# Order of set-up, of the leftover batches and of the last stores in a two-layer conditioned kernel

## The diff under test

U's chunk 0 is used ahead of the norm, W is loaded by ScalarE's queue, W is turned ahead of the styles on VectorE, W's squares come later, and x of batches 1 and 2 is loaded later among and behind the chunks. In the first step of the loop next_h(3) and late_h(0) come right behind the first tile, and add_rank(3) behind the third. The copy of x1 of a batch is split from its scaling, the additions to the leftover batches come later in each step, with a buffer of their own for the turned output of batch 1. The last eight stores are issued by two queues, four each.

```diff
...
         late_x1 = slots[2][:, NT, :]
-        late_z = u_rows[:, 0:TB * RUN].rearrange("p (n k) -> p n k", k=RUN)
+        late_z = [u_rows[:, 0:TB * RUN].rearrange("p (n k) -> p n k", k=RUN),
+                  xt_early[0][:, :, :].rearrange("p c s -> p (c s)").rearrange("p (n k) -> p n k", k=RUN)]
         late_stack = [part[:, :, :].rearrange("p c k -> p (c k)") for part in (vt_hi, vt_lo)]
...
                 step(b, last=b == B - 1)
+
+        def store_half(eng, b, m, some_quads):
+            part = slice(m * TB // 2, (m + 1) * TB // 2)
+            eng.wait_ge(end_step, END_OPS * (m + 2))
+            for a in some_quads:
+                eng.dma_start(out_v[b][a][:, part, :], z_blocks[b % 2][quads[a], part, :])\
+                    .then_inc(out_stored[b % 2], 16)
...
             eng.dma_start(cond_rows[:, :], cond).then_inc(cond_loaded, 16)
-            for a in range(QUADS):
-                eng.dma_start(affine_rows[quads[a], :, :], affine_v[a]).then_inc(affine_loaded, 16)
-            for a in range(QUADS):
-                eng.dma_start(w_blocks[quads[a], :, :], w_v[a]).then_inc(weight_loaded, 16)
-            eng.wait_ge(affine_loaded, 16 * QUADS)
+            eng.dma_start(affine_rows, affine_v).then_inc(affine_loaded, 16)
             load_x(0)
+            eng.wait_ge(weight_loaded, 16 * QUADS)
             for q in range(CHUNKS):
                 load_dec(q)
-                if q == 2:
+                if q == 4:
                     load_x(1)
-            for b in range(EARLY, EARLY + 4):
+            eng.wait_ge(dec_loaded[(CHUNKS - 2) % DEC_BUFS][MT - 1], 16 * ((CHUNKS - 2) // DEC_BUFS + 1))
+            load_x(EARLY)
+            eng.wait_ge(xt_turned, CT * 2)
+            load_x(EARLY + 1)
+            for b in range(EARLY + 2, EARLY + 4):
                 eng.wait_ge(xt_turned, CT * (b - 1))
...
+                    for m in range(2):
+                        store_half(eng, b, m, (0, 1))
...
         def _(eng):
+            for a in range(QUADS):
+                eng.dma_start(w_blocks[quads[a], :, :], w_v[a]).then_inc(weight_loaded, 16)
             eng.dma_start(col_rows[0:CT, :].rearrange("c (a j) -> c a j", a=QUADS),
...
                           bias.rearrange("(a c j) -> c a j", a=QUADS, c=CT)).then_inc(cols_loaded, 16)
-            eng.wait_ge(v_zeroed, 1)
...
             eng.activation(cols[:, :], h_ps[:, MT * B:MT * B + 2 * CT], ACT.Identity).then_inc(small_kept, 1)
-            eng.dma_start(dec_last[:, :, :], dec_v[:, :, C * K:(C + 1) * K]).then_inc(last_loaded, 16)
...
+            eng.wait_ge(v_zeroed, 1)
+            for g in range(4):
+                eng.dma_start(v_raw[g * GR:g * GR + K, :], v_mat).then_inc(v_loaded, 16)
+            eng.dma_start(dec_last[:, :, :], dec_v[:, :, C * K:(C + 1) * K]).then_inc(last_loaded, 16)
...
-            def split_x1(b, c0):
-                n = b - EARLY
...
             def scale_y(b, t):
...
-            keep_w(0)
-            keep_w(1)
...
-            for c in range(2, CT):
+            for c in range(CT):
+                keep_w(c)
+            split_early_x(0, 0)
+            eng.wait_ge(bdec_zeroed, 1)
+            for g in range(4):
+                eng.dma_start(bdec_last[:, g, 0:K], b_dec[C * K:(C + 1) * K].rearrange("(a k) -> a k", a=1))\
+                    .then_inc(bdec_last_loaded, 16)
+            for c in range(1, CT):
+                split_early_x(0, c)
+            keep_rows(0)
+            for c in range(CT):
                 square_w(c)
-            for c in range(CT):
-                split_early_x(0, c)
+            keep_rows(1)
+            eng.wait_ge(v_ordered, 1)
+            eng.activation(v_stat[:, :], v_perm[:, :], ACT.Identity).then_inc(v_hi_done, 1)
             eng.wait_ge(norm_step, 1)
             eng.activation(inv[:, :, :], var[:, :, :], ACT.Sqrt).then_inc(root_ready, 1)
-            keep_rows(0)
-            eng.wait_ge(v_ordered, 1)
-            eng.activation(v_stat[:, :], v_perm[:, :], ACT.Identity).then_inc(v_hi_done, 1)
             keep_early_y(0, 0)
-            keep_rows(1)
+            keep_early_y(0, 1)
+            keep_rows(2)
             eng.wait_ge(v_turned, 1)
...
             last.then_inc(vt_hi_done, 1)
-            keep_early_y(0, 1)
+            for a in range(QUADS):
+                eng.dma_start(bdec_col[quads[a], :, :], bdec_v[a]).then_inc(bdec_loaded, 16)
             keep_early_y(0, 2)
-            keep_rows(2)
+            keep_rows(3)
+            keep_early_y(0, 3)
+            keep_rows(4)
             for c in range(CT):
                 split_early_x(1, c)
-            keep_early_y(0, 3)
-            keep_rows(3)
+            keep_rows(5)
+            keep_early_y(1, 0)
             eng.wait_ge(va_done, 1)
...
                 last.then_inc(va_hi_done, 1)
-            keep_rows(4)
-            keep_rows(5)
-            keep_early_y(1, 0)
+            keep_rows(6)
             keep_early_y(1, 1)
-            keep_rows(6)
-            keep_early_y(1, 2)
             keep_rows(7)
             copy_xt(EARLY, 0)
+            keep_early_y(1, 2)
             keep_early_y(1, 3)
...
             stack_h(EARLY)
-            for c0 in range(0, CT, 2):
-                split_x1(EARLY, c0)
+
+            def keep_x1(b, c0):
+                n = b - EARLY
+                eng.wait_ge(x1_done, CT * n + c0 + 2)
+                if n == 0:
+                    eng.wait_ge(xm_lo_done, CT * b + c0 + 2)
+                if n >= 2:
+                    eng.wait_ge(z_ready, NT * (n - 2) + c0 + 2)
+                eng.activation(x1t[b % 2][:, c0:c0 + 2, :], xt_ps[:, c0:c0 + 2, :], ACT.Identity).then_inc(x1_kept, 2)
+
+            def split_one(b, c):
+                eng.wait_ge(x1_done, CT * (b - EARLY) + c + 1)
+                eng.activation(xm_hi[b % 2][:, c, :], xt_ps[:, c, :], ACT.Identity,
+                               scale=s_tab[:, c, b:b + 1]).then_inc(xm_hi_done, 1)
+
+            for c in range(CT):
+                split_one(EARLY, c)
+            keep_x1(EARLY, 0)
+            keep_x1(EARLY, 2)
             stack_h(EARLY + 1)
...
                 scale_y(b, 0)
+                if b == EARLY:
+                    scale_y(b, 1)
                 if not last:
-                    split_x1(b + 1, 0)
-                    scale_y(b, 1)
-                    split_x1(b + 1, 2)
+                    for c0 in range(0, CT, 2):
+                        keep_x1(b + 1, c0)
+                        split_one(b + 1, c0)
+                        split_one(b + 1, c0 + 1)
+                        if c0 == 0 and b > EARLY:
+                            scale_y(b, 1)
                     if stack_in(b) is not None:
...
                         .then_inc(half_scaled, 1)
+                for m in range(2):
+                    store_half(eng, b, m, (2, 3))
...
+            turn_w(0)
+            turn_w(1)
+            turn_w(2)
+            split_w(0)
+            turn_w(3)
+            split_w(1)
             eng.wait_ge(small_kept, 1)
...
                                      ALU.mult, ALU.add).then_inc(s_ready, 1)
-            eng.wait_ge(s_ready, 1)
-            eng.tensor_tensor(style_sq[:, :, :], s_tab[:, :, :], s_tab[:, :, :], ALU.mult).then_inc(s_squared, 1)
-
-            turn_w(0)
...
-            turn_w(3)
+            turn_x(0, 0)
             split_w(2)
-            turn_x(0, 0)
+            turn_x(0, 1)
             split_w(3)
-            for c in range(1, CT):
+            split_early_x(0, 0)
+            for c in range(2, CT):
                 turn_x(0, c)
...
             split_early_x(0, CT - 1)
+            eng.wait_ge(s_ready, 1)
+            eng.tensor_tensor(style_sq[:, :, :], s_tab[:, :, :], s_tab[:, :, :], ALU.mult).then_inc(s_squared, 1)
...
                     .broadcast_to([P, ranks, CT, B]), ALU.add).then_inc(u_kept, 1)
-            for c in range(CT):
+            stack_h(EARLY)
+            turn_x(EARLY + 1, 0)
+            for c in range(CT):
+                split_x1(EARLY, c)
+            for c in range(1, CT):
                 turn_x(EARLY + 1, c)
-            stack_h(EARLY)
-            for c in range(CT):
-                split_x1(EARLY, c)
             stack_h(EARLY + 1)
...
                         turn_x(b + 2, c)
-                if tile_in(b - 1) is not None:
-                    turn_late_z(tile_in(b - 1))
                 if b > EARLY:
...
                     split_x1(b + 1, 3)
-                    if i is not None:
-                        add_late_x(i)
+                if tile_in(b - 1) is not None:
+                    turn_late_z(tile_in(b - 1))
                 turn_z(b, 0)
...
                 turn_z(b, 1)
+                if i is not None:
+                    add_late_x(i)
                 if b + 2 < B:
...
                     add_x1(b - 1, 3)
+                if tile_in(b - 1) is not None:
+                    add_late(tile_in(b - 1))
                 clip(b, 0)
...
                     return
-                if tile_in(b) is not None:
```

(59 more changed lines are left out.)

## What the kernel has to compute

```python
# layer 0: a low-rank matrix of each batch
U = (cond @ W_dec + b_dec).reshape(16, 513, 30)
param = einsum('bik,kj->bij', U, V)                # V: 30 x 512
x1 = x + (einsum('bsd,bde->bse', x, param[:, :-1]) + param[:, -1:])
# layer 1: a modulated linear map
styles = cond @ (affine_w / 16).T + affine_b       # 16 x 512
ws = weight[None] * styles[:, None, :]
dcoefs = rsqrt(sum(ws * ws, axis=2) + 1e-8)
y = einsum('blc,oc->blo', x1 * styles[:, None, :], weight) * dcoefs[:, None, :]
out = x1 + clip(y + bias, -256, 256)
```

## The kernel as it stood

| | before |
|---|---|
| median time | 292.87 us |
| the profiled execution | 293.86 us, span 292.1 us |
| PE busy | 262.7 us, 90% |
| ACT, DVE, POOL busy | 190.1, 176.2, 119.3 us |
| HBM read and written | 34.44 and 16.78 MB |

### One profiled run, no edit

The page is one execution under the profiler, slowest core; times in us unless marked ns, Lnnn a source line. Parts: engine busy times, 40 slices in busy tenths (PEclk is TensorE's granted clock), DMA queues, the critical chain, the costliest instruction groups (busy, mean ns, idle before and its releaser), DMA issues.

```text
span 292.1 us, 4571 instructions
## 1 busy us (share of the span) xinstructions
PE 262.7 (90%) x1627; PEld 196.5 (67%) x1627; DVE 176.2 (60%) x323; ACT 190.1 (65%) x303; POOL 119.3 (41%) x134
## 2 busy tenths in 40 slices
PE   0989999957958999999999999997999999999990
PEld 0885663614735776778787777685878787878880
DVE  0195242101577397959697858859778887662542
ACT  2185345510269798778787879785878788797430
POOL 4100000003000437566675744764657575556640
PEclk9995999985997999999999999999999999999997
DMA  7999999999724607584939390998583915074555
GB/s 167 227 344 384 247 348 360 383 317 217 152 70 75 144 1 162 128 182 108 205 95 221 104 233 17 222 223 186 143 169 111 203 41 144 2 205 99 131 145 144
DMA packets 79915, 51.52 MB, mean 176 GB/s; under 512 B 3468, under 2 KB 79772, under 8 KB 79892
## 3 DMA queue, kind: packets, MB, share of 16 engines
q1 hardware_dynamic: 78816, 50.88, 68.9%
q10 hardware_dynamic: 1076, 0.34, 0.7%
HBM read 34.44 MB, written 16.78 MB: 175 GB/s over the span
## 4 chain that ended last, share of the span: by engine, by line
PE 72%; DMA 8%; DVE 6%; ACT 5%; SPq 3%; issue 2%; POOLq 0%; POOL 0%; ACTq 0%; DVEq 0%
PE y_ps L817 16%; PE y_ps L818 15%; PE y_ps L819 15%; DMA dec<-in_L_cond_W_dec_dram 5%; PE h_ps L765 4%; PE y_ps L757 4%; PE xt_ps L788 4%; PE xt_ps L817 2%; PE xt_ps L819 2%; PE xt_ps L818 2%; DMA y<-in_L_cond_affine_w_dram 2%; PE r_ps L854 2%; DMA out_dram<-u_rows 1%; SPq L251 1%; ACT xm_hi L358 1%
## 5 line engine op out<-in xcount | busy, mean ns | idle before, releaser
L817 PE MATMUL y_ps<-xm_hi,w_hi 128*128 128x512 f32 (+1 forms) x224 | 89.8, 401 | 0.2 <-DVE xm_lo L486 0.2
L818 PE MATMUL y_ps<-xm_lo,w_hi 128*128 128x512 f32 (+1 forms) x224 | 87.9, 393 | 0.0
L819 PE MATMUL y_ps<-xm_hi,w_lo 128*128 128x512 f32 (+1 forms) x224 | 87.3, 390 | 0.0
L697 POOL TENSOR_TENSOR y<-y,x1t 128x512 f32<-128x512 f32 x54 | 69.9, 1294 | 8.0
L486 DVE SCALAR_TENSOR_TENSOR xm_lo<-xt_ps,s_tab,xm_hi 128x512 fp32r<-128x512 f32 x56 | 40.8, 746 | 43.5 <-ACT xm_hi L358 43.5
L368 ACT ACTIVATE y<-y_ps,cols,d_tab 128x512 f32<-128x512 f32 x55 | 42.6, 778 | 36.3 <-PE y_ps L819 34.0
L691 POOL TENSOR_SCALAR y<-y 128x512 f32<-128x512 f32 x54 | 33.1, 614 | 75.1 <-ACT y L368 75.1
L817 PEld LDWEIGHTS y_ps<-xm_hi,w_hi 128*128 128x128 f32 x224 | 42.3, 189 | 12.8 <-ACT y L368 2.5
L819 PEld LDWEIGHTS y_ps<-xm_hi,w_lo 128*128 128x128 f32 x224 | 42.2, 189 | 9.4
L818 PEld LDWEIGHTS y_ps<-xm_lo,w_hi 128*128 128x128 f32 x224 | 42.3, 189 | 8.3
L475 DVE STREAM_TRANSPOSE dec<-x_blocks 128x512 f32<-128x512 f32 x56 | 34.8, 679 | 18.2 <-DMA x_blocks<-in_x_dram 17.9
(11 more groups left out here) (116 smaller groups left out, 259.9 us busy)
## 6 DMA issues: line engine op xcount, KB each, us to landing
x_blocks<-in_x_dram SPq DMA_DIRECT2D x64, 256.0 KB, 4.7
dec<-in_L_cond_W_dec_dram SPq DMA_DIRECT2D x16, 960.0 KB, 11.3
out_dram<-z_blocks SPq DMA_DIRECT2D x52, 256.0 KB, 3.8
out_dram<-u_rows SPq DMA_DIRECT2D x8, 256.0 KB, 4.5
z_blocks<-in_L_cond_weight_dram SPq DMA_DIRECT2D x4, 256.0 KB, 6.0
out_dram<-z_blocks SPq DMA_DIRECT2D x8, 128.0 KB, 2.2
y<-in_L_cond_affine_w_dram SPq DMA_DIRECT2D x4, 128.0 KB, 3.1
z_blocks<-in_L_cond_V_dram ACTq DMA_DIRECT2D x4, 60.0 KB, 3.0
```

The lines of the kernel that those rows point to most:

```text
L697: eng.tensor_tensor(y[:, t, :], y[:, t, :], x1t[b % 2][:, t, :], ALU.add).then_inc(z_ready, 1)
L817: eng.matmul(bank[:, cols], w_hi[:, c, out_cols], xm_hi[b % 2][:, c, cols], start=c == 0, stop=False)
L818: eng.matmul(bank[:, cols], w_hi[:, c, out_cols], xm_lo[b % 2][:, c, cols], start=False, stop=False)
L819: last = eng.matmul(bank[:, cols], w_lo[:, c, out_cols], xm_hi[b % 2][:, c, cols], start=False, stop=c == CT - 1)
```

## Forecast, written ahead of the run

TensorE was taken to set the pace from about 97 us, set-up being a race between W_dec chunks and TensorE. Gains of 9 + 1.3 + 1.5 + 1.5 = 13.3 us took 292.87 to 279.5 us, range 275 to 286.

## Measured

The kernel now needs 0.93% less time.

The median went from 292.87 to 290.09 us (13 executions each; 288.67 to 292.29 after): ratio 0.9907, 95% interval 0.9877 to 0.9936, so about 2.7 us faster by the ratio (2.8 by the medians), where 13.4 were forecast. The profiled execution took 291.59 us, 1.5 us more than the median, span 289.8 us; PE busy 259.6 us, ACT 190.1, DVE 176.1, POOL 119.5.

The account below looks back on a forecast made before the run.

Parts of the forecast that it names:

- Set-up, forecast 9 us: Set-up, before TensorE sets the pace: 2 us earlier start, 5.3 waits and 3 clock saved, less 1.5 new waits, about 9 us.
- the 5.3 us and the 3 us of clock: Set-up: TensorE's 5.3 us of waits for chunks, mostly chunk 7, and 3 us from the lowered clock were to vanish.
- 19 in the forecast: Set-up: W on its own queue and its transposes freed from the styles let chunk 0 be used at about 19 us.
- The first step of the loop, forecast 1.3 us of gain: First step of the loop: rank products of batch 3 moved behind two tiles save 1.3 us.
- The loop and the end, forecast 3 us: Later steps and last stores: 1.5 us from leftover additions and 1.5 us from two store queues.
- the second buffer and later additions for the leftover batches: Loop: they save about 1.5 of the 2.7 us TensorE waited for the leftover batches.
- two queues for the last stores: End: eight issues in one queue took 3.95 us; with two queues the last issue comes about 1.5 us earlier.
- The rival, late styles and 297 us: Set-up: columns behind W, styles some 5 us later, TensorE stalls at low clock, about 297 us; slower by over 1%: 0.02.

## Afterwards

### Why the prediction was wrong

The forecast was 279.5 us (275 to 286), 13.4 us faster; measured were 290.09 us, 2.8 us less than before. The direction was right. There were two main causes. The bytes that must arrive up to x of batch 2, which the change leaves as they are, set the pace of set-up: batch 2 was turned at 71.7 us before and at 71.8 us after. And the new order of the loop's first step cost 4.9 us. Set-up brought about 7 us less than forecast and the first step about 6; the loop and the end gave some 2 us more than forecast.

**Set-up, forecast 9 us, measured about 2.** The step was "with the chunks' stream closed up and x of batch 2 behind it, I take the 5.3 us and the 3 us of clock to vanish". It took the stream of the chunks of W_dec to have a gap, as chunk 3 has to wait until chunk 0 is used. There was none. Between 30 and 40 us the rate was 256 GB/s, against 383 in the 10 us before, but the DMA engines were fully busy (share 1.11): it was the load of x of batch 1. Nor did chunk 3 wait for TensorE: chunk 0 was done with at 27.6 us, and chunk 3 was issued at 30.8, as SyncE was still issuing that x. The change moved that load to 40 to 50 us, and the low rate went with it. Chunk 7 landed at 67.7 us before and at 67.5 after. TensorE used chunk 0 at 20.9 us (19 in the forecast), 3.3 us earlier than before, and then waited 3.1 us for chunk 7 all the same, with the low clock behind it. When 1.84 MB of two chunks was not loaded (U is then not the reference's) and every instruction stayed, batch 2 was turned 4.6 us earlier and the kernel took 285.69 us. When the small loads of the columns went ahead of W and W landed 3.7 us later, it took 293.83 us.

Nor was the wait for chunk 7 worth its length. With x of batch 2 held until chunk 7 had landed, that wait went and the kernel still took 290.82 us: VectorE waited for x of batch 2, with the additions that TensorE needed queued behind. With the additions put ahead of that turn as well, x by U of batch 2 started 3.3 us earlier and the kernel took 288.11 us. The forecast added up waits of one engine and did not ask what would end next.

The 2.2 us of set-up in the two traces are in part luck. Nearly all of them, 2.1 us, arose behind chunk 7, and 0.8 us of these because its last half was used in 1.0 us, at the higher clock, and not in 1.8. With the old set-up and only the loop and the end changed it took 1.0 us as well, and with the new set-up and W late it took 1.8.

**The first step of the loop, forecast 1.3 us of gain, measured about 4.9 us of loss.** The step was "rank products of batch 3 moved behind two tiles save 1.3 us". The wait of 1.3 us for the copy of batch 3 did go. But ScalarE copies, scales and stacks batch 3 only after those products, and in its queue this work stands ahead of the scaling of the last but one tile of batch 2. It began that work at 99.8 us and scaled the tile at 106.1; TensorE waited 1.2 and 2.8 us for two banks, and twelve products at 0.63 instead of 0.40 us, each taking 0.2 us longer start to start, added about 2.4 us. Net of the waits of the old order, 4.9 us are left. With the first step put back on all three engines and all else of the change kept, the kernel took 285.90 us, 4.2 us less by the medians, and all of the 4.9 us between the traces arise before the next step is over. That the loss runs through ScalarE's queue is read from the trace; no run moved one of the three orders alone.

**The loop and the end, forecast 3 us, held and more.** The steps were the second buffer and later additions for the leftover batches, 1.5 us, and two queues for the last stores, 1.5 us. The waits of 2.7 us for the leftover additions are gone, not only 1.5 us of them. Most steps with a leftover tile also became shorter, 13.70 instead of 13.86 us, though no wait is seen in them; why is open. At the end two queues issued the stores in 2.0 instead of 3.95 us, and from the last transpose to the end it took 4.2 instead of 5.1 us: 0.9 us, not 1.5. With only these parts the kernel took 288.62 us (0.8 to 5.7 us less than before), and its trace is 5.2 us shorter behind set-up.

**The rival, late styles and 297 us.** The prediction's strongest way to a slower kernel was that the columns queue behind W, the styles come some 5 us late, and TensorE stalls at a low clock. Its first half came true: the columns queued behind W and the styles' products began at 14.7 instead of 9.9 us. The rest did not: chunk 7 landed no later than before. With the styles early again the kernel took 293.83 us and was not faster, but W was late in it too, so what late styles cost alone is not shown. The Trainium skill, page "Trainium Kernel Development and Optimization", section "Key Constraints", says that transfers issued from several engines share the same DMA engines and that only issue time is saved. The traces agree: at the end the issue time halved, and in set-up two queues moved the same bytes by the same moment.

The balance in the traces: 2.2 us from set-up (82.3 to 80.1), 5.2 from the loop and the end, less 4.9 in the first step, is 2.5 us; the spans differ by 2.3 us. Executions of one kernel differ by up to 3.6 us with the full change and by more with the kernel before, and set-up has a large part in it as far as the traces show: the same old set-up ended at 82.3 us in one trace and at 79.5 in another. So its share is known only to a microsecond or two. By medians it is 288.62 less 285.90, the kernels without and with the new set-up that share the old first step: 2.7 us.

### What to carry to other kernels

Before a stretch of low transfer rate is called a gap, read the DMA share beside it: at a share of 1 or more there was none here, reordering the loads only moved the low rate, and the last needed byte came no sooner. A wait of 3 us that ends just before another engine's wait can be worth nothing alone, as here; find both ends, then move both. When a product is moved later to spare TensorE a wait, follow its reader on the next engine down to the bank or buffer that TensorE needs back.

### What the runs showed of the hardware

- Loads of x alone ran at 222 GB/s with the DMA engines fully busy (share 1.23), those of W_dec at up to 384 (share 1.05). By the code x comes in runs of 512 bytes and W_dec in runs of 1,920. So 1.05 MB of x takes 4.7 us, where the rate of the chunks would make it 2.7. The Trainium skill, page "DMA: Bandwidth & Descriptors", section "Specifications", gives 512 B and more as the size for line rate. Here the loads in runs of 512 B did not reach the rate of the longer runs, and the measurement decides. By the code one load of x fills 32 partitions and one of W_dec 128; no run separates that from the length of the runs.
- TensorE's clock in the same instructions was not the same from one execution to the next. The kernel before and the one with only the loop and the end changed have the same set-up; between 20 and 30 us, where TensorE goes through the norm's 32 small products and then the use of chunk 0, the granted clock was 0.66 in one and 0.53 in the other, and the norm's products took 4.54 and 6.61 us. Where the norm comes later, the clock between 30 and 40 us, behind it, was 0.66 in the full change, 0.83 with only the load of x of batch 2 moved and 1.00 with fewer bytes. At the lower level, 1.2 GHz, a tile takes 5.3 instead of 2.8 us. The full change's executions lie between 288.67 and 292.29 us, with mean clocks from 0.960 to 0.975.
